# Maxima over partitions through two TensorE turns, and the quantised network with GpSimd in its slots

## The chip, the cores and the metric

One core of a Trainium2 chip. The metric is the device time of one execution in microseconds (us); lower is better. The engines are TensorE (PE in the profile; PEld is its weight load), VectorE (DVE), ScalarE (ACT), GpSimd (POOL) and SyncE (SP, which issues the DMAs). GpSimd can't read PSUM.

## The reference

32 samples of 114 rows (37 image patches with a class token, 77 words) and 256 columns in float32, called h. Five steps follow on each other:

```
h = concat(patch embedding, word embedding)
h = h + attention0(layernorm(h))      # 16 heads of 16, causal
h = h + experts(layernorm(h))         # top 4 of 64 small experts, silu, x + out * scale
h = h + attention1(layernorm(h))      # 16 heads of 64, causal
h = h + quant_ffn(layernorm(h))
```

The last step is what the change is mostly about:

```
def act_fake_quant(x, clip):          # one scale for the whole tensor
    scale = sigmoid(clip) * max(abs(x)) / 127
    return clip(round(x / scale), -128, 127) * scale
def weight_fake_quant(w):             # one scale per row
    scale = max(abs(w), axis=1) / 127
    return clip(round(w / scale), -128, 127) * scale
xq = act_fake_quant(x, clip_x)
gate = xq @ wq(w_gate).T ; up = xq @ wq(w_up).T        # 704 columns each
a  = act_fake_quant(silu(gate) * up, clip_down)
out = a @ wq(w_down).T
```

Both activations have one scale for the whole tensor, so all of x must be known before the first gate product and all of silu(gate) * up before the first down product.

## The kernel before

All of h stays in SBUF as `H` (114 partitions, 32 samples, 256). The work goes in 16 pairs of samples, one slot to a pair; `run_slots` (L62) writes out slot 0 and slot 15 and puts the others in a loop of two slots. Each engine has its own instruction order inside a block; a block ends with a meeting of all engines. The stages are: embedding, first attention, scales of the second attention's weights (`scale_weights`, L155, from 444 us), experts, second attention (to 1415 us), and `quant_ffn` (L1324) in four blocks.

`scale_weights`: VectorE reduces three ranges of weights to one column each (L172), GpSimd takes the maximum over the 128 partitions (`partition_all_reduce`, L197), and VectorE makes powers of two from it (L180 to L192). The next block is that of the experts; in it GpSimd's first instruction is part of the layernorm's root (L341, L343), which takes VectorE's moments (L328, L337), and VectorE's normalised rows (L349) wait for it.

In both attentions ScalarE's exponentials of one pair are eight instructions for each of four groups (L701). In the second one ScalarE's order at the start is: values out of PSUM (L677), exponentials, the turned rows out of PSUM (L661), whose low half (L833 on VectorE) TensorE's next products (L257 to L259) wait for.

`quant_ffn`, first block (`global_scale(0, ...)`, L1368 on): VectorE reduces the 16 maxima of the pairs (L1375), GpSimd makes the two sigmoids (L1399 to L1403) and the maximum over the partitions (L1405), VectorE makes the scale, its reciprocal and the scales of the gate and up rows (L1380 to L1385).

Second block, gate/up. For a pair: ScalarE scales and rounds the rows by adding 12582912 (`round_rows`, L1514, 512 elements), VectorE takes that off again and clips in two passes (`quantize`, L1433 and L1437, bf16), TensorE turns the rows into one PSUM bank (`turn`, L1475, four bf16 turns), ScalarE copies them out (`copy_out`, L1507), and TensorE multiplies them with six tiles of weights, for gate and up, two k each: 24 products of 228 columns (`gate_up`, L1487), each tile in a bank of its own. ScalarE takes silu of a gate (L1522), VectorE multiplies it with the up half (`product`, L1442), and a tile's bank is free again after that product. VectorE also reduces the six tiles of the pair before to one maximum (`absmax`, L1448). The orders in slot p: TensorE: tiles 0 to 3, turn of pair p+1, tiles 4 and 5. ScalarE: silu 0, rounding of p+1, silu 1 to 4, copy of p+1, silu 5. VectorE: products 0 and 1, the two rounding passes of p+1, product 2, absmax of p-1, products 3 to 5. GpSimd has one memset of the last tile's unused partitions (L1424), which VectorE waits for ahead of its first rounding.

Third block (`global_scale(1, ...)`): the same for silu(gate) * up, and then a 256 column row of down scales, spread over all partitions with two diagonal tiles (L1389), a product with ones (L1412) and a copy (L1392).

Fourth block, down: for each sample ScalarE rounds the 684 columns of six tiles (L1591), VectorE clips them in two passes (L1552, L1558), TensorE makes six products of 256 columns into one of two banks (L1605), the last of them over 64 partitions, VectorE multiplies with the down scales (L1563) and adds h (L1568), and SyncE writes the sample out (L1618). TensorE waits for the addition of two samples before.

## Time and profile before

| | |
|---|---|
| median of three runs | 1583.91 us (1583.81 to 1584.89) |
| the profiled execution | 1584.31 us |
| its span, first to last instruction | 1582.5 us |
| TensorE products / weight loads | 1389.2 us (88%) / 1183.9 us (75%) |
| VectorE | 1078.6 us (68%), 2471 instructions |
| ScalarE | 967.7 us (61%), 3419 instructions |
| GpSimd | 401.8 us (25%), 444 instructions |
| mean granted TensorE clock | 0.925 of full speed |

A share is an average over stages that differ. Spans of products overlap, since they are pipelined, so a TensorE that is shown as busy throughout may still run at half its clock; the granted clock is shown for each stretch. A wait names the instruction that came last; "issue" as a releaser means that the profile shows nothing that the engine waited for.

### The profile page before, as it was taken

To read this page: it belongs to the slowest core of one execution; us is meant where nothing else is said; L and a number is where in the kernel's file an instruction comes from. 1 tells how busy PE (TensorE), PEld (TensorE's weight loads), DVE (VectorE), ACT (ScalarE), POOL (GpSimd) and SP (SyncE) were. 2 spreads that over 40 slices of the span, in tenths; PEclk is the share of its full clock that TensorE was granted. 3 is DMA by queue.
4 is the path that set the end of the run, shared out by engine and by line. 5 is a ranking of instruction groups with operands and counts; after the bars stand their busy time and mean duration, and the time that the engine had idled before them with its cause. 6 is when DMAs were issued, how large, how long until landed. Compare 5 with 4: busy or idle time off the path is not lost. (4 is left out here: it accounts for less than half of the span.)

```text
span 1582.5 us, 40751 instructions
## 1 busy us (share of the span) xinstructions
PE 1389.2 (88%) x14506; PEld 1183.9 (75%) x14506; DVE 1078.6 (68%) x2471; ACT 967.7 (61%) x3419; POOL 401.8 (25%) x444
## 2 busy tenths in 40 slices
PE   3509999999929999999998899999999999956669
PEld 2407888888719999999997788888888888844445
DVE  5407888888627877777775566667767676636887
ACT  1107999999815544544443677777767767725654
POOL 5603444444411111221220132222322222220000
PEclk9759999999959999999999999999999999977865
DMA  6210001100000000000000000000000000000002
GB/s 213 91 45 15 28 27 33 33 27 27 1 14 8 14 13 7 13 13 7 13 7 1 1 2 2 0 0 0 0 0 0 0 0 0 0 1 0 0 24 71
DMA packets 17380, 29.69 MB, mean 19 GB/s; under 512 B 2737, under 2 KB 7919, under 8 KB 17330
## 3 DMA queue, kind: packets, MB, share of 16 engines
q1 hardware_dynamic: 15794, 26.50, 5.4%
q0 software_dynamic: 1536, 2.53, 0.6%
q8 instruction: 30, 0.49, 0.1%
q14 instruction: 20, 0.16, 0.0%
HBM read 24.07 MB, written 3.74 MB: 18 GB/s over the span
## 5 line engine op out<-in xcount | busy, mean ns | idle before, releaser
L1131 ACT ACTIVATE f_silu<-f_psD 128x228 f32<-128x228 f32 x256 | 92.2, 360 | 189.7 <-PE f_psD L259 188.3
L799 DVE TENSOR_REDUCE a_rmax<-a_psS 114x8 f32<-114x912 f32 x128 | 141.7, 1107 | 78.7 <-PE a_psS L506 76.1
L701 ACT ACTIVATE a_E<-a_E,a_exp_scale 114x114 f32<-114x114 f32 x512 | 191.6, 382 | 0.4 <-DVE a_E L805 0.4
L773 POOL TENSOR_TENSOR a_E<-a_E,a_rinv 114x912 f32<-114x912 f32 x64 | 109.3, 1710 | 285.8 <-DVE a_rinv L813 285.8
L833 DVE TENSOR_TENSOR a_qkT_low<-a_psM,a_qkT_high 128x456 f16<-128x456 f32 (+1 forms) x192 | 118.7, 625 | 63.0 <-ACT a_qkT_high L667 53.1
L1248 DVE TENSOR_TENSOR f_hid<-f_silu,f_psW 128x228 f32<-128x228 f32 x256 | 99.8, 390 | 82.2 <-ACT f_silu L1131 65.1
L701 ACT ACTIVATE f_x<-f_x 114x114 f32<-114x114 f32 x512 | 144.1, 290 | 0.0
L257 PE MATMUL f_psU<-f_late_high,f_hid_high 128*114 128x256 bf16 x512 | 141.6, 277 | 0.4 <-DVE H L1268 0.3
L257 PE MATMUL a_psM<-a_xT_high,a_late_high 128*128 128x228 f16 x512 | 136.6, 267 | 4.6 <-DVE a_xT_low L833 4.6
L259 PE MATMUL f_psU<-f_late_high,f_hid_low 128*114 128x256 bf16 x512 | 139.5, 273 | 0.0
L258 PE MATMUL f_psU<-f_late_low,f_hid_high 128*114 128x256 bf16 x512 | 139.5, 273 | 0.0
L773 POOL TENSOR_TENSOR f_x<-f_x,a_rinv 114x912 f32<-114x912 f32 x64 | 108.8, 1710 | 119.6 <-DVE a_rinv L813 119.6
L257 PE MATMUL f_psD<-f_xT_high,f_late_high 128*128 128x228 bf16 x512 | 134.9, 264 | 2.0 <-ACT f_wT L1116 0.5
L259 PE MATMUL a_psM<-a_xT_high,a_late_low 128*128 128x228 f16 x512 | 135.3, 264 | 0.0
L258 PE MATMUL a_psM<-a_xT_low,a_late_high 128*128 128x228 f16 x512 | 135.1, 264 | 0.0
L259 PE MATMUL f_psD<-f_xT_high,f_late_low 128*128 128x228 bf16 x512 | 133.9, 261 | 0.0
L258 PE MATMUL f_psD<-f_xT_low,f_late_high 128*128 128x228 bf16 x512 | 133.7, 261 | 0.0
L693 ACT ACTIVATE a_pT<-a_psT 114x912 f32<-114x912 f32 x128 | 118.2, 924 | 20.4 <-PE a_psT L518 20.0
L667 ACT ACTIVATE a_qkT_high<-a_psM 128x456 f16<-128x456 f32 (+1 forms) x160 | 85.6, 547 | 69.1 <-PE a_psM L259 63.0
L833 DVE TENSOR_TENSOR a_oT_low<-a_psM,a_oT_high 128x228 bf16<-128x228 f32 (+1 forms) x128 | 64.4, 503 | 68.5 <-ACT a_oT_high L685 58.8
L568 PE MATMUL a_psM<-a_pT,a_v 114*32 114x114 f32 (+1 forms) x2048 | 103.7, 269 | 4.8 <-ACT a_pT L693 4.8
L1254 DVE TENSOR_TENSOR f_hid_low<-f_hid,f_hid_high 128x228 bf16<-128x228 f32 x256 | 100.0, 391 | 0.2 <-ACT f_hid_high L1124 0.2
(240 smaller groups left out, 4225.6 us busy)
## 6 DMA issues: line engine op xcount, KB each, us to landing
a_next_piece<-f_late_dram SPq DMA_DIRECT2D x16, 256.0 KB, 2.8
a_after_piece<-a_late_dram SPq DMA_DIRECT2D x16, 256.0 KB, 3.0
f_next_piece<-a_late_dram SPq DMA_DIRECT2D x16, 256.0 KB, 2.7
f_x<-patches_dram SPq DMA_DIRECT2D x11, 333.0 KB, 5.3
out_dram<-H SPq DMA_DIRECT2D x32, 114.0 KB
H<-tok_rows SPq DMA_DIRECT2D x32, 37.0 KB
raw_f_gate<-f_gate_dram SPq DMA_DIRECT2D x1, 768.0 KB, 4.2
raw_f_up<-f_up_dram SPq DMA_DIRECT2D x1, 768.0 KB, 5.7
```

What stands on the lines that cost most here:

```text
L257: pe.matmul(out, ah, bh, start=start, stop=False, skip_group_check=True)
L258: pe.matmul(out, ah, bl, start=False, stop=False, skip_group_check=True)
L259: return pe.matmul(out, al, bh, start=False, stop=stop, skip_group_check=True)
L568: m = pe.matmul(bank[g * ROW:(g + 1) * ROW, b * S:(b + 1) * S], v[q.p0 % 2][d // 2][0:S, HPT * tile + row // ROW, :], pT[d % 2][0:S, 4 * e ...
L693: act.activation(pT[d % 2][0:S], psT[0:S, :, 0:S], ACT.Copy).then_inc(pT_done, 1)
L701: m = act.activation(E[d][0:S, n, :], E[d][0:S, n, :], ACT.Exp, scale=scale, accum_out=rsum[d][0:S, n:n + 1])
L773: pool.tensor_tensor(E[d][0:S], E[d][0:S], rinv[d][0:S, :].unsqueeze(2).to_broadcast([S, 8, S]), ALU.mult).then_inc(scaled, 1)
L799: dve.tensor_reduce(rmax[d % 2][0:S, :], psS[0:S, :, 0:S], AX.X, ALU.max).then_inc(max_done, 1)
L833: dve.tensor_tensor(low, bank[:, 0:width], high, ALU.subtract).then_inc(copied[k], 1)
L1131: act.activation(act_s[j % 2][:].rearrange("p s k -> p (s k)"), psD[j % 2][:, 0:PAIR], ACT.Silu).then_inc(silu_done, 1)
L1248: dve.tensor_tensor(hid[j % 2][:].rearrange("p s k -> p (s k)"), act_s[k][:].rearrange("p s k -> p (s k)"), psW[k][:, 0:PAIR], ALU.mult).t ...
L1254: dve.tensor_tensor(low, hid[j % 2][:].rearrange("p s k -> p (s k)"), high, ALU.subtract).then_inc(hid_low, 1)
```

## The change

- `run_slots` gets a number of slots that are written out at the end (`tail`, 1 as before; 3 in the gate/up block).
- Both places where GpSimd reduced over partitions, three uses in all, do it now so: TensorE turns the columns of maxima into rows, VectorE reduces each row to one number and copies it 128 times, TensorE turns that back. A product with ones, the diagonal tiles and the copy of the down scales move from the third block to the first two; the second factor of the down scales is applied in `rescale`.
- The sigmoids are made in `scale_weights`.
- One ScalarE instruction on a single column (Exp or Silu) stands at the start of both attentions, of the experts and in the first block of `quant_ffn`, so that ScalarE loads its table there.
- Gate/up block: the rows stay float32 and are turned as such. GpSimd multiplies with 1/scale, adds 12582912 and takes the minimum, and takes the maximum, for the pair two ahead; pair 0 is done by VectorE. The 12582912 is taken off in ScalarE's copy of the turned rows. For tile 2 ScalarE copies the up half out of PSUM with its scale (`up_copy`) and GpSimd multiplies it with silu. `sg` has a buffer for each tile, so the silu waits for no VectorE product but, in tile 2, for GpSimd's. The turn stands after tile 2.
- Down block: VectorE's addition goes; `rescale` writes to SBUF, GpSimd adds it to h, TensorE waits for `rescale`, and SyncE for GpSimd.

```diff
+            dve.wait_ge(row_done, 1)
+            dve.tensor_reduce(top[:, 0:1], rows[0:3, :], AX.X, ALU.max).then_inc(step, 1)
+            dve.wait_ge(step, 3)
+            dve.tensor_copy(toprow[:, :], top[:, 0:1].to_broadcast([3, P])).then_inc(step, 1)
+            dve.wait_ge(all_done, 1)
+            dve.tensor_tensor(all_max[:], whole[:, 0:3], least[:], ALU.max).then_inc(step, 1)
...
+        @block.tensor
+        def _(pe):
+            pe.wait_ge(own_done, 3)
+            pe.transpose(rows[0:3, :], own_max[:, 0:3], c["ident"][:, :]).then_inc(row_done, 1)
+            pe.wait_ge(step, 4)
+            pe.transpose(whole[:, 0:3], toprow[0:3, :], c["ident"][0:3, 0:3]).then_inc(all_done, 1)
...
+            act.activation(rsum[0][:, 0:1], c["eps"][:, 0:1], ACT.Exp)
...
+            act.activation(act_s[0][:, 0, 0:1], c["eps"][:, 0:1], ACT.Silu)
...
+                dve.tensor_reduce(own[0:npart, k:k + 1], parts, AX.X, ALU.max).then_inc(own_done, 1)
                 if k == 0:
+                    dve.memset(unround[:], -ROUND)
+                    dve.memset(pause[:], 0.0)
                     for h in range(KC):
+                        dve.tensor_scalar(diag[:, h, :], ident[:], wscale[:, 2 * ITILES + h:2 * ITILES + h + 1], None,
+                                          ALU.mult).then_inc(diag_done, 1)
+                dve.wait_ge(turned, 2 * k + 1)
+                dve.tensor_reduce(top[0:1, k:k + 1], bank[6][0:1, 0:npart], AX.X, ALU.max).then_inc(own_done, 1)
+                dve.wait_ge(own_done, 4 * k + 2)
+                dve.tensor_copy(toprow[0:1, :], top[0:1, k:k + 1].to_broadcast([1, P])).then_inc(own_done, 1)
+                dve.wait_ge(turned, 2 * k + 2)
+                dve.tensor_scalar(qs[:, k:k + 1], bank[7][:, 0:1], sigma[:, k:k + 1], 1.0 / QMAX, ALU.mult,
+                                  ALU.mult).then_inc(own_done, 1)
+                dve.wait_ge(own_done, 4 * k + 4)
+                dve.reciprocal(qr[:, k:k + 1], qs[:, k:k + 1])
                 if k == 0:
+                    dve.tensor_scalar(gsc[:], wscale[:, 0:2 * ITILES], qs[:, 0:1], None, ALU.mult)
 
             @block.tensor
             def _(pe):
+                pe.wait_ge(own_done, 4 * k + 1)
+                pe.transpose(bank[6][0:1, 0:npart], own[0:npart, k:k + 1], ident[0:npart, 0:npart]).then_inc(turned, 1)
+                pe.wait_ge(own_done, 4 * k + 3)
+                pe.transpose(bank[7][:, 0:1], toprow[0:1, :], ident[0:1, 0:1]).then_inc(turned, 1)
+
+            if k == 0:
+                @block.scalar
+                def _(act):
+                    act.activation(y[0][:, 0:1], c["eps"][:, 0:1], ACT.Silu)
+
+    global_scale(0, xabs[0:S, :], S)
...
+            def divide(q):
+                if not (q.first or q.p0 == 1 and q.i is None):
+                    pool.wait_ge(xT_filled, q.val(1, -1))
+                pool.tensor_tensor(xr[q.p0 % 2][0:S], pair_of(xs, q), spread(qr[0:S, 0:1]), ALU.mult).then_inc(xr_done, 1)
+            def clip(q):
+                x = xr[q.p0 % 2][0:S]
+                pool.tensor_scalar(x, x, ROUND, ROUND + QMAX, ALU.add, ALU.min).then_inc(xr_done, 1)
+                pool.wait_ge(xr_done, q.val(2, 2))
+                pool.tensor_tensor(pause[:, 1:2], pause[:, 0:1], pause[:, 0:1], ALU.mult)
+                pool.tensor_scalar(x, x, ROUND - QMAX - 1.0, None, ALU.max).then_inc(xq_done, 1)
+            def product(p):
+                pool.wait_ge(sg_done, p.val(M, AT_POOL + 1))
+                pool.wait_ge(ups_done, p.val(1, 1))
+                if ahead(p, 2):
+                    pool.wait_ge(xr_done, p.shift(2).val(2, 1))
+                pool.tensor_tensor(a[:, AT_POOL, columns(p)], ups[p.p0 % 2][:].rearrange("p s k -> p (s k)"),
+                                   sg[AT_POOL][:].rearrange("p s k -> p (s k)"), ALU.mult).then_inc(apool_done, 1)
+            pool.memset(a[IROWS[-1]:P, ITILES - 1, :], 0.0).then_inc(apool_done, 1)
+            pool.wait_ge(apool_done, 1)
+            pool.wait_ge(xq_done, 1)
+            divide(Pair(1))
+            pool.wait_ge(xr_done, 3)
+            clip(Pair(1))
+            def slot(p):
+                if ahead(p, 2):
+                    divide(p.shift(2))
+                product(p)
+                if ahead(p, 2):
+                    clip(p.shift(2))
+            run_slots(pool, slot, 3)
...
+            x = xr[0][0:S]
+            dve.tensor_tensor(x, xs[0:S, 0:2, :], qr[0:S, 0:1].unsqueeze(2).to_broadcast([S, 2, D]), ALU.mult).then_inc(xr_done, 1)
+            dve.wait_ge(xr_done, 1)
+            dve.tensor_scalar(x, x, ROUND, ROUND + QMAX, ALU.add, ALU.min).then_inc(xr_done, 1)
+            dve.wait_ge(xr_done, 2)
+            dve.tensor_scalar(x, x, ROUND - QMAX - 1.0, None, ALU.max).then_inc(xq_done, 1)
+            dve.wait_ge(spread_done, 1)
+            dve.tensor_copy(downscale[:], bank[6][:, 0:D]).then_inc(diag_done, 1)
+            dve.wait_ge(apool_done, 1)
+                product(p, 0)
+                product(p, 1)
+                if not p.first:
+                    absmax(p.shift(-1))
+                product(p, 3)
+                product(p, 4)
+                product(p, 5)
+            run_slots(dve, slot, 3)
...
+                        m = pe.transpose(bank[k][:, (2 * kc + s) * S:(2 * kc + s + 1) * S],
+                                         xr[k][0:S, s, kc * P:(kc + 1) * P], ident[0:S, 0:S])
@@ -1481,7 +1524,12 @@
+                    if m == AT_POOL:
+                        pe.wait_ge(ups_done, p.val(1, 0))
+                    else:
+                        pe.wait_ge(a_done, p.val(len(ON_DVE), ON_DVE.index(m) + 1 - len(ON_DVE)))
+                elif m == 4:
+                    pe.wait_ge(diag_done, KC + 1)
@@ -1490,52 +1538,53 @@
+            pe.matmul(bank[6][:, 0:D], c["ones"][:, :], diag[:].rearrange("p h k -> p (h k)"), start=True,
+                      stop=True).then_inc(spread_done, 1)
+                    if m == 2 and ahead(p, 1):
+            run_slots(pe, slot, 3)
+            def silu(p, m):
+                r = IROWS[m]
+                act.wait_ge(gu_done, p.val(M, m + 1))
+                act.activation(sg[m][0:r].rearrange("p s k -> p (s k)"), bank[2 + m][0:r, 0:PAIR],
+                               ACT.Silu, scale=gsc[0:r, m:m + 1]).then_inc(sg_done, 1)
+            def up_copy(p):
+                if not (p.first or p.p0 == 1 and p.i is None):
+                    act.wait_ge(apool_done, p.val(1, 0))
+                act.activation(ups[p.p0 % 2][:].rearrange("p s k -> p (s k)"), bank[2 + AT_POOL][:, PAIR:2 * PAIR], ACT.Identity,
+                               scale=gsc[:, ITILES + AT_POOL:ITILES + AT_POOL + 1]).then_inc(ups_done, 1)
+                act.activation(xqT[k][:].rearrange("p c s k -> p (c s k)"), bank[k][:, 0:2 * PAIR], ACT.Identity,
+                               bias=unround[:, 0:1]).then_inc(xT_copied, 1)
+                    if m == AT_POOL and not p.first:
+                        act.wait_ge(apool_done, p.val(1, 1))
+                    if m == AT_POOL:
+                        up_copy(p)
+                    if m == 4 and ahead(p, 1):
+            run_slots(act, slot, 3)
+    global_scale(1, aabs[:], P)
...
-                dve.tensor_tensor(bank[s][0:S, 0:D], bank[s][0:S, 0:D], downscale[0:S, :], ALU.mult).then_inc(step_done, 1)
-            def residual(p, s):
-                dve.wait_ge(step_done, p.val(2, s + 1))
-                h = rows_of(H, p, s)
-                dve.tensor_tensor(h, h, bank[s][0:S, 0:D], ALU.add).then_inc(h_done, 1)
+                dve.wait_ge(h_done, p.val(2, s + 1))
+                dve.scalar_tensor_tensor(y[s][0:S, :], bank[s][0:S, 0:D], qs[0:S, 1:2], downscale[0:S, :], ALU.mult,
+                                         ALU.mult).then_inc(step_done, 1)
@@ -1573,13 +1619,23 @@
-                    if not p.first:
-                        residual(p.shift(-1), s)
-                residual(Pair(NPAIR - 1), s)
+        @block.gpsimd
+        def _(pool):
+            for s in range(2):
+                pool.memset(y[s][0:S, :], 0.0).then_inc(h_done, 1)
+            def slot(p):
+                for s in range(2):
+                    pool.wait_ge(step_done, p.val(2, s + 1))
+                    h = rows_of(H, p, s)
+                    pool.tensor_tensor(h, h, y[s][0:S, :], ALU.add).then_inc(h_done, 1)
+            run_slots(pool, slot)
@@ -1599,7 +1655,7 @@
-                        pe.wait_ge(h_done, p.val(2, s - 1))
+                        pe.wait_ge(step_done, p.val(2, s - 1))
@@ -1612,7 +1668,7 @@
-                    sp.wait_ge(h_done, p.val(2, s + 1))
+                    sp.wait_ge(h_done, p.val(2, s + 3))
```

## Rows read from the trace of the kernel before

**Rows 1.** The chain that ended last, in order of time: start us, us, what.

```profile
1526.41 52.46 PE f_ps L1605 x192
...
1579.36 0.42 DVE H L1568
```

**Rows 2.** Stretches: us, PE, PEld, DVE, ACT, POOL busy (x), PEclk, DMA share, GB/s.

```profile
1440.00:1460.00 20.00, 14.03 (x107) 10.24 (x108) 16.35 (x32) 12.08 (x29) 0.00 (x0) 0.83 0.00 0
...
1530.00:1540.00 10.00, 10.00 (x39) 6.63 (x38) 8.82 (x26) 5.93 (x7) 0.00 (x0) 0.50 0.24 70
...
1519.00:1520.00 1.00, 0.00 (x0) 0.00 (x0) 1.00 (x1) 0.00 (x0) 0.00 (x0) 0.57 0.00 0
```

**Rows 3.** Waits of the gate/up stage, 1441 to 1514 us: us in total, times, longest.

```profile
PE f_ps L1475 <- DVE f_xq L1437: 18.1, 13, 1.9
```

**Rows 4.** Timeline of gate/up slots: start us, us, engine line op, count [idle before <-releaser].

```profile
1441.17 0.54 ACT L1507 ACTIVATE f_xqT<-f_ps 128x456 bf16<-128x456 bf16 x1
...
1481.16 1.74 PE L1487 MATMUL f_ps<-f_xqT,f_guT 128*128 128x228 bf16 x16 [0.55 <-ACT f_xqT L1507]
...
1484.80 0.37 PE L1475 MATMUL f_ps<-identb,f_xq 114*128 114x114 bf16 x4 [1.89 <-DVE f_xq L1437]
...
1485.60 0.45 ACT L1522 ACTIVATE f_sg<-f_ps,f_gsc 128x228 f32<-128x228 f32 x1 [1.58 <-PE f_ps L1487]
1485.95 0.54 ACT L1507 ACTIVATE f_xqT<-f_ps 128x456 bf16<-128x456 bf16 x1
...
1513.31 0.54 ACT L1507 ACTIVATE f_xqT<-f_ps 128x456 bf16<-128x456 bf16 x1
```

**Rows 5.** Timeline around the first maximum and the start of the experts.

```profile
444.08 0.29 DVE L172 TENSOR_REDUCE wmax<-a_range 128x1 f32<-128x8 f32 x3 [0.32 <-PEq L473]
...
450.04 0.38 POOL L197 PARTITION_ALL_REDUCE wmax_all<-wmax  x1 [13.32 <-issue]
...
452.72 0.25 DVE L337 BATCH_NORM_AGGREGATE f_mv<-f_stats 114x2 f32<-114x6 f32 x2
...
459.88 0.18 POOL L341 TENSOR_TENSOR f_vareps<-f_mv,eps 114x2 f32<-114x2 f32 x1 [9.46 <-issue]
```

**Rows 6.** Timeline around the second maximum and the start of gate/up.

```profile
1415.61 0.17 DVE L1375 TENSOR_REDUCE f_gcol<-f_absmax 114x1 f32<-114x16 f32 x1
...
1423.05 0.38 POOL L1405 PARTITION_ALL_REDUCE f_gtmp<-f_gcol  x1 [5.95 <-issue]
...
1424.29 3.13 POOL L1424 MEMSET f_a<- 64x3648 f32 x1 [0.86 <-POOLq L1368]
...
1429.47 3.22 PE L1487 MATMUL f_ps<-f_xqT,f_guT 128*128 128x228 bf16 x16 [0.64 <-ACT f_xqT L1507]
```

**Rows 7.** Timeline around the third maximum.

```profile
1518.84 1.58 DVE L1448 TENSOR_REDUCE f_aabs<-f_a 128x1 f32<-128x1368 f32 x1
...
1522.49 1.22 PE L1412 MATMUL f_ps<-f_diag,ones 128*128 128x256 f32 x2 [5.93 <-DVE f_diag L1389]
...
1524.48 4.39 ACT L1591 ACTIVATE f_ar<-f_a,round,f_qr 128x684 f32<-128x684 f32 x5 [7.43 <-PEq L1368]
```

**Rows 8.** Timeline of the second attention's start, of DVE, ACT and PE.

```profile
882.72 1.11 DVE L805 TENSOR_TENSOR a_E<-a_psS,a_rmax 114x912 f32<-114x912 f32 x1
...
883.62 1.28 ACT L701 ACT_TABLE_LOAD   x1
...
889.61 0.35 PE L257 MATMUL a_psM<-a_xT_high,a_late_high 128*128 128x228 f16 x1 [3.65 <-DVE a_xT_low L833]
```

**Rows 9.** Groups of GpSimd instructions: xcount | busy us, mean ns | idle before.

```profile
L773 POOL TENSOR_TENSOR a_E<-a_E,a_rinv 114x912 f32<-114x912 f32 x64 | 109.3, 1710 | 285.8 <-DVE a_rinv L813 285.8
...
L300 POOL TENSOR_SCALAR_AFFINE_SELECT sel<-sel 128x2048 bf16<-128x2048 bf16 x2 | 4.8, 2400 | 0.1
```

**Rows 10.** Timeline: four f32 turns, clock at 1.00 and at 0.50.

```profile
885.35 0.61 PE L536 MATMUL a_psM<-ident,a_xn 114*128 114x114 f32 x4
...
461.71 1.02 PE L1040 MATMUL f_psM<-ident,f_xn 114*128 114x114 f32 x4 [18.42 <-DVE f_xn L349]
```

More of the change, by code:

```diff
@@ L59, in shift, with run_slots @@
         return Pair(self.p0 + n, self.i)
-def run_slots(eng, slot):
+def run_slots(eng, slot, tail=1):
     slot(Pair(0))
-    with eng.Fori(0, (NPAIR - 2) // 2) as i:
+    with eng.Fori(0, (NPAIR - 1 - tail) // 2) as i:
         slot(Pair(1, i))
         slot(Pair(2, i))
-    slot(Pair(NPAIR - 1))
+    for n in range(NPAIR - tail, NPAIR):
+        slot(Pair(n))
 def rows_of(H, p, s):
@@ L164, in scale_weights @@
     undo = sb("wundo", [P, 3], F32)
-    step, reduced = sem("wscale_step"), sem("wscale_reduced")
+    sig = sb("sig", [P, 3, 2], F32)
+    rows, whole = psum("wmax_rows", [P, P], F32), psum("wmax_whole", [P, 4], F32)
+    step, own_done, row_done, all_done, sig_step = (sem("wscale_" + n) for n in ("step", "own", "row", "all", "sig"))
     kinds = list(A1_PIECES.values())
@@ L187, in _ @@
             dve.tensor_scalar(undo[:].bitcast(I32), exps[:], float(-TOP_EXP * ONE_EXP), None, ALU.add).then_inc(step, 1)
[L188 removed]
+            dve.wait_ge(step, 8)
             for k, (a, b) in enumerate(kinds):
@@ L1333, in quant_ffn @@
     diag = sb(name + "diag", [P, KC, P], F32)
-    xq = [sb(name + f"xq{k}", [P, 2, D], BF16) for k in range(2)]
-    xr = sb(name + "xr", [P, 2, D], F32)
-    xc = sb(name + "xc", [P, 2, D], BF16)
+    xr = [sb(name + f"xr{k}", [P, 2, D], F32) for k in range(2)]
     xqT = [sb(name + f"xqT{k}", [P, KC, 2, S], BF16) for k in range(2)]
-    sg = [sb(name + f"sg{k}", [P, 2, S], F32) for k in range(3)]
+    unround = sb(name + "unround", [P, 1], F32)
+    pause = sb(name + "pause", [P, 2], F32)
+    ups = [sb(name + f"ups{k}", [P, 2, S], F32) for k in range(2)]
+    sg = [sb(name + f"sg{m}", [P, 2, S], F32) for m in range(ITILES)]
     a = sb(name + "a", [P, ITILES, B * S], F32)
@@ L1357, in columns @@
         return bass.ds(n, PAIR) if not isinstance(n, int) else slice(n, n + PAIR)
-    step_sem = sem(name + "scale_step")
-    gcol = sb(name + "gcol", [P, 2], F32)
-    gtmp = sb(name + "gtmp", [P, 2], F32)
-    sigma = sb(name + "sigma", [P, 2], F32)
+    own_done, turned = sem(name + "own_done"), sem(name + "own_turned")
+    own = sb(name + "own", [P, 2], F32)
+    top = sb(name + "top", [P, 2], F32)
+    toprow = sb(name + "toprow", [P, P], F32)
     qs = sb(name + "qs", [P, 2], F32)
@@ L1418, in quant_ffn, with ahead, spread @@
+    global_scale(0, xabs[0:S, :], S)
     with nc.Block() as block:
         M = ITILES
+        AT_POOL, ON_DVE = 2, (0, 1, 3, 4, 5)
+        def ahead(p, n):
+            return p.i is not None or p.p0 + n < NPAIR
         @block.gpsimd
         def _(pool):
-            pool.memset(a[IROWS[-1]:P, ITILES - 1, :], 0.0).then_inc(pad_done, 1)
+            def spread(column):
+                return column.unsqueeze(2).to_broadcast([S, 2, D])
+            def divide(q):
[28 more added lines that the diff above has]
+            run_slots(pool, slot, 3)
@@ L1446, in absmax @@
             def absmax(p):
-                dve.wait_ge(a_done, p.val(M, M))
+                dve.wait_ge(apool_done, p.val(1, 2))
+                dve.wait_ge(a_done, p.val(len(ON_DVE), len(ON_DVE)))
                 dve.tensor_reduce(cell(aabs, p), a[:, :, columns(p)], AX.XY, ALU.max,
-                                  apply_absolute_value=True).then_inc(aabs_done, 1)
-            dve.wait_ge(pad_done, 1)
-            quantize(Pair(0))
-            def slot(p):
-                for m in range(M):
-                    product(p, m)
-                    if m == 1 and not p.last:
-                        quantize(p.shift(1))
-                    if m == 2 and not p.first:
-                        absmax(p.shift(-1))
@@ L1496, in slot @@
                     gate_up(p, m)
-                    if m == 3 and not p.last:
+                    if m == 2 and ahead(p, 1):
                         turn(p.shift(1))
-            run_slots(pe, slot)
+            run_slots(pe, slot, 3)
         @block.scalar
         def _(act):
+            def silu(p, m):
+                r = IROWS[m]
+                act.wait_ge(gu_done, p.val(M, m + 1))
[6 more added lines that the diff above has]
+                               scale=gsc[:, ITILES + AT_POOL:ITILES + AT_POOL + 1]).then_inc(ups_done, 1)
             def copy_out(q):
@@ L1529, in slot @@
                 for m in range(M):
+                    if m == AT_POOL and not p.first:
+                        act.wait_ge(apool_done, p.val(1, 1))
                     silu(p, m)
-                    if m == 0 and not p.last:
-                        round_rows(p.shift(1))
-                    if m == 4 and not p.last:
+                    if m == AT_POOL:
+                        up_copy(p)
+                    if m == 4 and ahead(p, 1):
                         copy_out(p.shift(1))
-            run_slots(act, slot)
-    global_scale(1, aabs[:].unsqueeze(1), P)
+            run_slots(act, slot, 3)
+    global_scale(1, aabs[:], P)
     with nc.Block() as block:
@@ L1637, in program @@
             "guT": sb("f1_guT", [P, 2, KC, INNER], BF16), "dT": sb("f1_dT", [P, ITILES, D], BF16),
-            "scale": sb("f1_scale", [P, 2 * ITILES + KC], F32), "clip": sb("f1_clip", [P, 2], F32),
+            "scale": sb("f1_scale", [P, 2 * ITILES + KC], F32), "clip": sb("f1_clip", [P, 2], F32), "sigma": sb("f1_sigma", [P, 2], F32),
         }
```

112 lines of the change are left out of this document (24 added, 88 removed).

## The prediction

> **What bounds the kernel now.** I read the chain of waits first, then the stage table, then the timelines of the three places where a maximum is taken over all partitions, and then one slot of the gate/up stage.
>
> The chain [rows 1] is 52.46 us of TensorE, 192 products without a gap. So the whole down stage of the quantised network is TensorE's: 52.46 / 32 = 1.64 us a sample. The stage table [rows 2] says why it is so slow: TensorE is busy 10.00 of 10.00 us there at a granted clock of 0.50 (1.2 GHz), while VectorE has 8.82 us of work, 1.45 us a sample.
>
> The gate/up stage is another matter. TensorE works 14.03 of 20 us, VectorE 16.35, ScalarE 12.08, and the copies of the turned rows come every (1513.31 - 1441.17) / 13 = 5.55 us [rows 2, 4]. Its waits [rows 3] name the cause: TensorE waits 18.1 us in 13 slots for the rounded rows of the next pair, 1.4 us a slot. One slot [rows 4]: products from 1481.16, four gate/up groups done by 1482.9, then nothing until the turn at 1484.80, because VectorE rounds after two products and ScalarE's rounding pass; then silu at 1485.60, copy at 1485.95 for 0.54, and the next slot starts 0.1 later. 3.64 + 0.80 + 0.35 + 0.54 + 0.13 = 5.46 us. It is a loop of dependences, with no engine full.
>
> Between the stages the engines stand still. At 444 us the maximum of the weights takes 450.04 + 0.38 - 444.37 = 6.05 us, and GpSimd's next ordinary instruction, whose input was ready at 452.97, starts only at 459.88, with "issue" as its releaser [rows 5]. At 1415.6 the next one takes until 1423.43 [rows 6]. The third, near 1521, is inside a gap of 4.06 us [rows 7].
>
> **The change, part by part.** The sum is made against the profiled execution, 1584.31 us (span 1582.5), 0.4 us above the median of 1583.91.
>
> *First maximum (444 us).* The GpSimd reduction goes; two f32 turns, a reduction and a copy on VectorE come. A lone cold turn: four took 1.02 us [rows 10], 0.26 each; alone with its latency I take 0.45 (ends 0.26 and 1.02). A tiny VectorE reduction is 0.17 [rows 6], its copy the same. 2 x 0.45 + 2 x 0.17 + 0.2 for hand-overs = 1.45 instead of 6.05: 4.6 saved. The added reciprocal costs 0.1; the exponential and the other sigmoid steps run on GpSimd beside it. The late start at 459.88 goes too: 459.88 - 453.02 = 6.85. I take it to be the way back from the reduction's code, since the idle time is "issue" before and behind that instruction alone. Sum 11.4, ends 4.5 (the way back stays) and 11.9.
> The Trainium skill (GPSIMD Engine Reference, Instruction dispatch) gives about 6 us for the first call of freshly loaded code, with nothing visible in the profile. The 5.95 us of idle "issue" before the second reduction agree [rows 6]; the page has no price for the way back, and by it alone the gain here would be 6.85 less and the time 1548.
>
> *Exponential's table early.* In the second attention VectorE's first scores are ready at 883.83, ScalarE loads a table from 883.62 to 884.90, and TensorE starts 1.0 us late behind it, at 889.61 after 3.65 idle us [rows 8]. Loaded at the start of the stage, beside TensorE's first products, it saves 1.0. Up to 3.4 if the shorter gap keeps the clock from falling; at least 0. The other early loads: before the experts the silu waited for TensorE anyway, 0; the one ahead of the gate/up stage lies beside the maximum.
>
> *Second maximum.* From 1415.61 to the next block at 1424.29 it is 8.7 us [rows 6]. After: reduction 0.17; two diagonal tiles and memsets 0.75 while TensorE turns; reduction 0.17, copy 0.2, turn 0.45, three small scale steps 0.65, block change 0.3 = 2.65. Saved 6.05 (ends 5 and 6.5).
>
> *Head of the gate/up stage.* Before, VectorE waits behind a 3.13 us memset, and products start 5.2 us after the block [rows 6]. After: three VectorE passes over 512 elements, 1.7 with waits; a cold f32 turn 1.05; then the ones product, some 1.2 (1.22 beside the third maximum [rows 7]; ScalarE's copy now lies under it): 3.95. Saved 1.25 (ends 0 and 2).
>
> *Slots.* ScalarE's pass (0.80), VectorE's two rounding passes and one product leave. GpSimd gets a divide, two clips, a tiny product and one of six gate products; ScalarE a copy of 228 (0.36); the turn is f32, 0.61 warm [rows 10]. The rounded rows are made two pairs ahead, so the turn waits for nothing. The loop is then: three gate/up groups 12 x 0.109 = 1.30 (sixteen products took 1.74 in [rows 4]), turn 0.61, one group 0.43, last group with latency 0.60, silu 0.35, copy 0.54, hand-over 0.13 = 3.96. I take 4.0. Work per slot of the others: VectorE 16.35 / 20 x 5.55 = 4.54, less 0.42 + 0.29 - overlap 0.05 and less 0.39 = 3.5; ScalarE 12.08 / 20 x 5.55 = 3.35 - 0.80 + 0.36 = 2.9; TensorE 24 x 0.109 + 0.61 = 3.2. The tight one is GpSimd. Two-input rate: 1.71 us for 912 elements, 1.87 ns each [rows 9], so divide (512) 0.96 to 1.15, product (228) 0.5. One-input: 2.40 us for 2048, 1.17 ns each [rows 9], so a clip is 0.6 to 0.75; as dear as two inputs, 1.15. 1.05 + 0.55 + 2 x 0.7 + 0.2 + waits 0.3 = 3.5, upper end 4.6, lower end 3.1. What stands behind it: ScalarE's third silu of the next pair waits for the GpSimd product, VectorE's maximum as well, so above 4.0 GpSimd sets the slot.
> The Trainium skill (GPSIMD Engine Reference, Elementwise: side-by-side cycle accounting) counts 2.6 cycles an element for two inputs and calls VectorE the engine for such work. An estimate from its figure is 4.4 us a slot, with a total of 1547. The trace's 1.87 ns is under its 2.17.
>
> The stage: before, 1429.47 to 1520.42, 90.95 us. After: slot 0 cold 6.1 (twenty products at 0.19, turn 1.05, silu, copy; GpSimd's pair 1 is ready at about 6.1 us after the block, when the turn wants it), slot 1 4.8, thirteen at 4.0 = 52.0, the last, in which VectorE runs out, 6.1. That is 69.0; saved 21.95 (ends: slots of 3.8, 24.5; of 4.6, 14).
>
> *Third maximum.* The 4.06 us from 1520.42 to 1524.48 [rows 7] hold block changes, scale steps, two diagonal tiles, a product and a copy; the reduction itself is 0.35 here. The tiles and the product have moved to the first of the two places. After: 0.35 + 0.17 + 0.45 + 0.4 + 0.45 + 0.4 + 0.3 = 2.6. Saved 1.45 (ends 0.5 and 2).
>
> *Down stage.* VectorE loses the addition (0.41 with 0.08 overlap: 1.45 to 1.1 a sample), GpSimd adds 256 elements in 0.5 to 0.65, and TensorE's wait for the bank comes a step earlier. All this lies beside TensorE's 1.64 us, which does not change: nothing saved. The clock was 1.00 when the gate/up stage ended and had fallen within 3 us of idle time, in the microsecond from 1519 [rows 2]; after the change some 7 us still lie between the last gate/up product and the first down product, with two tiny turns in them, so the stage begins cold and, its pattern being the same, stays cold. At the end the last addition is on the path: 0.42 on VectorE [rows 1] becomes about 0.6 plus a hand-over: 0.25 lost.
>
> Sum: 11.4 + 1.0 + 6.05 + 1.25 + 21.95 + 1.45 - 0.25 = 42.85. 1584.3 - 42.85 = 1541.5.
>
> **Rivals.**
> *GpSimd becomes the bound of the slots.* For: 3.5 of 4.0 us is my own count, one-input prices come from bf16 instructions, and every wait inside adds. Against: its product of a pair is wanted only a slot later. Price 13 x 0.6 = 8: 1549.5.
> *The way back stays.* If the idle time at 453 to 459.9 belongs to something else than the reduction: +6.85, 1548. Against: no other GpSimd instruction of that form has such idle time ahead.
> *The clock is high in the down stage.* If the stage started warm, TensorE would need about 0.9 a sample and VectorE's 1.1 to 1.2 with waits would set it: 32 x 0.44 = 14 less, 1527. Against: 50 us of unbroken products at 0.50 in the trace, and the gap before.
> *Slower than before.* GpSimd and VectorE hold each other up in the slots (both work on SBUF all the time now): GpSimd's product is late, ScalarE's third silu waits in front of everything else of its queue, and TensorE for both. The other gains are 20.9 us, so it decides from a slot of 5.55 + 20.9 / 13 = 7.15 us, twice my count for GpSimd; at 7.4 the time is 1587. Against: GpSimd's 1.71 us is steady in 64 instructions beside a busy VectorE.
>
> **How the numbers follow.** Forecast 0.61, GpSimd as bound 0.25, way back 0.05, warm down stage 0.07, slower 0.02. The forecast's own ends are 1536 and 1546; with GpSimd's upper end and some friction the range reaches 1553, and 1534 below; the warm case stays out. Measurement tells 0.2% (3 us) from no change. Faster 0.97, same 0.01, slower 0.02.
>
> **What would show it.** No GpSimd idle "issue" of microseconds behind 435 us; experts' first GpSimd instruction within 0.1 us of its input; copies of turned rows 3.9 to 4.2 us apart and TensorE's turn waiting for nothing; GpSimd's clips at 0.6 to 0.75 us; 52.5 us for the 192 down products at 0.50, with VectorE waiting more. The forecast is wrong if the copies are over 4.5 us apart, or if the down stage differs from 52.5 by over 2 us.

## The result and the profile after

The changed kernel takes 1558.43 us (median of 4, 1558.27 to 1559.22) where the kernel before took 1584.4 on the same chip: ratio 0.9832 [0.9817, 0.9848], a gain of 26 us. The forecast was 1541.5 with a range of 1534 to 1553. Direction right, size wrong by 17 us, and the time lies outside the range. The two spans are 1582.5 and 1557.1, 25.4 apart, and that difference can be laid out completely along landmarks of the two timelines:

| stretch | before | after | gain | forecast |
|---|---|---|---|---|
| start to the first reduction of weight maxima | 444.08 | 437.28 | 6.8 | 0 |
| from there to the experts' first GpSimd instruction | 15.80 | 4.22 | 11.6 | 11.4 |
| experts and second attention | 955.7 | 954.6 | 1.1 | 1.0 |
| second maximum, to the next block | 8.68 | 2.28 | 6.4 | 6.05 |
| head of gate/up, to its first product | 5.18 | 5.69 | -0.5 | 1.25 |
| gate/up stage | 90.95 | 91.97 | -1.0 | 21.95 |
| third maximum | 4.06 | 2.54 | 1.5 | 1.45 |
| down stage and end | 58.0 | 58.5 | -0.4 | -0.25 |

Five rows came as forecast within half a microsecond. One failed by 23 us, the head by 1.8, and the first row was not foreseen. The third row's 1.1 us is less than this stretch varies between profiles: it took from 951.45 to 956.82 us in the changed kernel and the eleven made from it below, which have the same instructions there. What the early table did is read from its place instead: TensorE's wait there was 3.65 us [rows 8] and is now 2.60.

```profile
871.84 0.35 PE L273 MATMUL a_psM<-a_xT_high,a_late_high 128*128 128x228 f16 x1 [2.60 <-DVE a_xT_low L850]
```

First maximum, after (timeline: start us, us, engine line op; lines are those of the changed kernel). It answers to [rows 5].

```profile
437.28 0.29 DVE L176 TENSOR_REDUCE wmax<-a_range 128x1 f32<-128x8 f32 x3 [0.33 <-PEq L489]
...
437.63 0.27 PE L203 MATMUL wmax_rows<-ident,wmax 128*3 128x128 f32 x1 [1.13 <-DVE wmax L176]
...
438.52 0.26 PE L205 MATMUL wmax_whole<-ident,wmax_row 3*128 3x3 f32 x1 [0.62 <-DVE wmax_row L182]
...
441.16 0.25 DVE L353 BATCH_NORM_AGGREGATE f_mv<-f_stats 114x2 f32<-114x6 f32 x2
441.50 0.19 POOL L357 TENSOR_TENSOR f_vareps<-f_mv,eps 114x2 f32<-114x2 f32 x1 [2.82 <-DVE f_mv L353]
```

A lone turn is 0.27 us, and GpSimd starts 0.09 after its input: the releaser is VectorE's aggregate, no longer "issue".

Second maximum and head, after. It answers to [rows 6].

```profile
1396.15 0.17 DVE L1389 TENSOR_REDUCE f_own<-f_absmax 114x1 f32<-114x16 f32 x1 [0.31 <-PEq L489]
...
1398.43 3.13 POOL L1456 MEMSET f_a<- 64x3648 f32 x1 [4.08 <-POOLq L1386]
1398.47 0.69 DVE L1488 TENSOR_TENSOR f_xr<-f_x,f_qr 114x512 f32<-114x512 f32 x1 [0.30 <-PEq L1386]
1399.19 2.65 DVE L1490 TENSOR_SCALAR f_xr<-f_xr 114x512 f32<-114x512 f32 x1
1401.88 0.43 DVE L1492 TENSOR_SCALAR f_xr<-f_xr 114x512 f32<-114x512 f32 x1
...
1404.12 2.46 PE L1535 MATMUL f_ps<-f_xqT,f_guT 128*128 128x228 bf16 x12
```

Two instructions of one shape on VectorE take 2.65 and 0.43 us. The long one ends at 1401.84, 0.28 us after GpSimd's memset (1398.43 + 3.13 = 1401.56).

GpSimd in the gate/up stage, groups of 1415 to 1480 us (xcount | busy us, mean ns | idle before), and below them the third and the fifteenth copy of turned rows, which answer to those of [rows 4].

```profile
L1443 POOL TENSOR_SCALAR f_xr<-f_xr 114x512 f32<-114x512 f32 x12 | 23.2, 1932 | 1.0
L1446 POOL TENSOR_SCALAR f_xr<-f_xr 114x512 f32<-114x512 f32 x11 | 16.4, 1492 | 0.7
L1439 POOL TENSOR_TENSOR f_xr<-f_x,f_qr 114x512 f32<-114x512 f32 x11 | 11.4, 1039 | 0.0
L1453 POOL TENSOR_TENSOR f_a<-f_ups,f_sg 128x228 f32 x11 | 7.3, 667 | 2.1 <-POOL f_xr L1439 2.1
L1445 POOL TENSOR_TENSOR f_pause<-f_pause 128x1 f32<-128x1 f32 x12 | 2.3, 193 | 1.0
```

```profile
1414.91 0.63 ACT L1570 ACTIVATE f_xqT<-f_ps,f_unround 128x456 bf16<-128x456 f32 x1
...
1483.53 0.63 ACT L1570 ACTIVATE f_xqT<-f_ps,f_unround 128x456 bf16<-128x456 f32 x1
```

(1483.53 - 1414.91) / 12 = 5.72 us a slot, against 5.55 before. GpSimd's five instructions are 1.04 + 0.67 + 1.93 + 0.19 + 1.49 = 5.32, and 0.40 lies between them. Of the 3.4 us for the two clips the forecast had 1.4.

The wait that replaced [rows 3] (us in total, times, longest; 1416 to 1488 us), and two stretches that answer to [rows 2].

```profile
PE f_ps L1518 <- POOL f_xr L1446: 19.2, 13, 1.9
```

```profile
1440.00:1460.00 20.00, 12.43 (x90) 9.62 (x91) 12.98 (x21) 10.63 (x26) 18.47 (x18) 0.88 0.00 0
1510.00:1520.00 10.00, 10.00 (x38) 6.59 (x37) 6.93 (x19) 5.79 (x7) 6.57 (x7) 0.50 0.25 72
```

TensorE waited 18.1 us in 13 slots for VectorE's rounded rows; it now waits 19.2 us in 13 slots for GpSimd's. VectorE fell from 16.35 to 12.98 of 20 us, as meant, and GpSimd is busy 18.47 of 20: it is the bound. In the down stage TensorE is full at 0.50, as before; only VectorE has less.

The chain of the down stage (start us, us, what) answers to [rows 1]; it follows the last sample but one, 186 products, and the 192 together end at 1553.01, 52.45 us after their start; the start of the first pass (ScalarE) to [rows 7].

```profile
1500.56 50.82 PE f_ps L1661 x186
...
1551.97 0.72 POOL H L1636
```

```profile
1498.63 1.80 ACT L1647 ACTIVATE f_ar<-f_a,round,f_qr 128x684 f32<-128x684 f32 x2 [5.48 <-PEq L1386]
```

Last, a stretch that the prediction did not look at: GpSimd's constants at the start, before the change and after.

```profile
15.13 0.18 POOL L285 IOTA iota<- 128x64 f32 x1 [11.59 <-issue]
```

```profile
3.61 0.18 POOL L301 IOTA iota<- 128x64 f32 x1
```

The 11.59 us of idle "issue" at 3.5 us into the kernel are gone, and 6.8 of them arrive at the first maximum.

### The profile page after: what moved, and what is told of

Read it like the earlier page. It is cut to its first block and busy times, and to the rows that moved or that the text cites. A ratio compares the mean times of both kernels' runs of the same rounds, so it can differ in the third digit from the quotient of the medians.

```text
span 1557.1 us, 40752 instructions
## 1 busy us (share of the span) xinstructions
PE 1388.8 (89%) x14512; PEld 1185.3 (76%) x14512; DVE 1057.3 (68%) x2399; ACT 964.9 (62%) x3423; POOL 512.8 (33%) x550
```

## Experiments

Theory G: the gate/up stage gained nothing because GpSimd's instructions cost far more than counted, and GpSimd bounds the slot. Rival P: they are slow because VectorE works beside them and holds them up. Rival L: the slot is a longer loop, in which GpSimd only waits.

**e1: the old gate/up block, everything else of the change.** The block of the kernel before (VectorE rounds, ScalarE passes) is put back.

> The kernel after with the gate/up block of the kernel before (ScalarE and VectorE round, VectorE makes all six products, bf16 turns); all else of the change stays. Theory G (GpSimd is what sets the new slots: 1.04 + 0.67 + 1.93 + 0.19 + 1.49 and hand-overs = 5.7 us, where the old slot was 5.55): the new slots bring nothing, so the time is that of the kernel after or 1 to 2 us less, 1556.5 to 1558.5. Rival S (the new slots gain and something else, such as the head of the stage, eats it): 1565 or more.

Measured 1557.1, ratio 0.9819 [0.98, 0.9838], beside 0.9832 for the whole change. The new gate/up block brings nothing; the 26 us are all from elsewhere.

**e2: without GpSimd's last clip** (rows below the lower limit stay unclipped).

```
-  pool.tensor_tensor(pause[:, 1:2], pause[:, 0:1], pause[:, 0:1], ALU.mult)
-  pool.tensor_scalar(x, x, ROUND - QMAX - 1.0, None, ALU.max).then_inc(xq_done, 1)
+  pool.tensor_tensor(pause[:, 1:2], pause[:, 0:1], pause[:, 0:1], ALU.mult).then_inc(xq_done, 1)
```

> The kernel after without GpSimd's second clip (the lower bound -128 of the rounded rows is left out, so part of the computation is missing). Theory G: GpSimd's slot falls from 5.70 to 4.2 us, the stage follows it: 13 x 1.5 = 19 to 20 us less than after, 1539. Rival L (the slot is set by the loop through TensorE and ScalarE or by VectorE, and GpSimd only waits in it): no change, 1558. Rival P (GpSimd's 1.93 and 1.49 us are time in which VectorE holds the port, so that one clip less makes the other longer): between, 1548 or more, with a first clip well over 1.93.

Measured 1535.73, ratio 0.9686 [0.967, 0.9702]. 1.49 us less work on GpSimd took 5.72 - 4.19 = 1.53 off the slot (third to fifteenth copy again): G, and L falls. The first clip stayed at 1.92 us. In the changed kernel one at 1403.59 had taken 1.95 with VectorE idle beside it but for one copy of 0.42 us. P falls.

**e3: ScalarE divides and rounds, GpSimd only clips, with one instruction.** The turn and the copy also go one and two tiles earlier.

```
-  pool.tensor_scalar(x, x, ROUND, ROUND + QMAX, ALU.add, ALU.min).then_inc(xr_done, 1)
...
-  pool.tensor_scalar(x, x, ROUND - QMAX - 1.0, None, ALU.max).then_inc(xq_done, 1)
+  pool.tensor_scalar(x, x, ROUND + QMAX, ROUND - QMAX - 1.0, ALU.min, ALU.max).then_inc(xq_done, 1)
...
+  act.activation(xr[q.p0 % 2][0:S], pair_of(xs, q), ACT.Identity, bias=c["round"][0:S, 0:1],
+                 scale=qr[0:S, 0:1]).then_inc(xr_done, 1)
```

> The kernel after with the division and the rounding on ScalarE again (one pass, 0.80 us, two pairs ahead), one GpSimd instruction for both clips, the product of tile 2 still on GpSimd, the turn after tile 1 and ScalarE's copy after tile 2. Theory G: GpSimd has 1.93 + 0.67 + 0.19 + hand-overs = 3.1 us a slot, ScalarE 3.7 and TensorE's loop about 4.0; slots of 4.1 to 4.4, 1539 to 1543. Rival L: no change, 1557 to 1558. If a GpSimd instruction costs by its two operations rather than by its operands, the clip is 1.9; if the add was the dear one, less.

Measured 1527.7, ratio 0.9631 [0.9615, 0.9647], slots of 3.58 us: 11 us under the lower of theory G's two times. The reason is in GpSimd's group (1415 to 1450 us), and the new bound in the stretch behind it:

```profile
L1441 POOL TENSOR_SCALAR f_xr<-f_xr 114x512 f32<-114x512 f32 x10 | 6.1, 614 | 0.7
```

```profile
1430.00:1440.00 10.00, 8.37 (x80) 7.19 (x79) 9.58 (x18) 10.00 (x27) 3.71 (x8) 1.00 0.00 0
```

The one clip, which does the work of two, takes 0.61 us, where G had 1.93: less than half of either. ScalarE is now full (10.00 of 10) and VectorE nearly so.

**e7, e8, e10: the price of the form.** The changed kernel, only GpSimd's clips written differently; values are the same.

```
changed  (add, min)        then (max)
e7       (add, min)        then (min, max)
e8       (add)             then (min, max)
e10      tensor_tensor add of a broadcast column, then (min, max)
```

> The changed kernel with the second clip (max with an immediate, no second operation, 1.49 us) written as (min, max), the form that took 0.61 us in the kernel where ScalarE rounds. Its values are the same. Theory K (the price follows the kind of operations): the second clip takes 0.6, the slot 4.85, the 16 slots 13 us less: 1545. Rival O (GpSimd's clips were slow because of what ran beside them or of the data they found, and 0.61 belongs to the other kernel's order): the second clip stays at 1.5 and the time at 1558.

> As the kernel before this one, and the first clip without its minimum: an addition alone, with the (min, max) form behind it. Theory K1 (it is the addition that is slow, 1.9 us): no gain over the (min, max) form alone, 1545. Theory K2 (it is the mixed pair of operations that is slow, and a single operation costs what the single max did): 1.5, 0.4 us a slot less, 1539. Theory K3 (an addition is as cheap as the pair of clips): 0.6, and GpSimd's slot is 3.2 us, under VectorE's 3.8: 1528.

> The changed kernel with GpSimd's two clips written as an addition of a broadcast column (tensor_tensor) and a (min, max) tensor_scalar. Theory K (the price follows the form; a tensor_tensor of 114x512 f32 takes 1.04 here, whatever it computes): GpSimd's slot 3.95 us, 1533. Rival T (an addition costs 1.5 in this form too): 1540, as with the addition as a tensor_scalar.

GpSimd's two groups in each, e7, e8, e10:

```profile
L1443 POOL TENSOR_SCALAR f_xr<-f_xr 114x512 f32<-114x512 f32 x13 | 25.0, 1922 | 0.0
...
L1446 POOL TENSOR_SCALAR f_xr<-f_xr 114x512 f32<-114x512 f32 x13 | 8.0, 612 | 0.9
```

```profile
L1443 POOL TENSOR_SCALAR f_xr<-f_xr 114x512 f32<-114x512 f32 x12 | 17.9, 1491 | 0.0
...
L1446 POOL TENSOR_SCALAR f_xr<-f_xr 114x512 f32<-114x512 f32 x13 | 8.0, 614 | 0.9
```

```profile
L1443 POOL TENSOR_TENSOR f_xr<-f_xr,round 114x512 f32<-114x512 f32 x12 | 12.5, 1040 | 0.0
...
L1446 POOL TENSOR_SCALAR f_xr<-f_xr 114x512 f32<-114x512 f32 x11 | 6.8, 615 | 0.7
```

| kernel | GpSimd's sum a slot | slot | us | ratio |
|---|---|---|---|---|
| changed | 5.32 | 5.72 | 1558.43 | 0.9832 [0.9817, 0.9848] |
| e7 | 4.43 | 4.82 | 1546.47 | 0.9756 [0.974, 0.9772] |
| e8 | 4.01 | 4.40 | 1540.26 | 0.9721 [0.9705, 0.9737] |
| e10 | 3.56 | 3.95 | 1531.41 | 0.966 [0.9644, 0.9676] |

Slot = sum + 0.39 to 0.40 every time, so GpSimd is the bound in all four, and the price hangs on the form, that is, on the kind and pair of operations: for 114x512 f32, (min, max) 0.61, tensor_tensor 1.04, a single add or max 1.49, (add, min) 1.93. That is theory K and, of e8's three, K2. e10 computes what the change computes, on the same engines, and its slot of 3.95 us is about the 4.0 that was forecast.

**e5: the first maximum by GpSimd's reduction again** (both sigmoids stay on GpSimd).

> The changed kernel with one thing put back: the first maximum goes over the partitions by GpSimd's partition_all_reduce again (both sigmoids stay on GpSimd). Theory C (the program that holds such a reduction pays for its code three times): the first GpSimd instruction of the span waits some 11.6 us again, which gives back the 6.8 us that the start lost; the reduction 4.6 us; the way back before the next GpSimd operation 6.85 us; in all +18.3: 1577. Rival D (the start got shorter for another reason, such as the constants made on GpSimd or the tables' order): the start stays as it is in the changed kernel and only the first maximum gives back 11.5: 1570.

Measured 1570.76, ratio 0.9912 [0.9895, 0.9929]: 12.3 us more than the changed kernel, as rival D had it; theory C was wrong.

```profile
3.85 0.19 POOL L295 IOTA iota<- 128x64 f32 x1 [0.30 <-issue]
...
445.19 0.38 POOL L207 PARTITION_ALL_REDUCE wmax_all<-wmax  x1 [5.61 <-issue]
...
455.33 0.18 POOL L351 TENSOR_TENSOR f_vareps<-f_mv,eps 114x2 f32<-114x2 f32 x1 [9.76 <-issue]
```

The reduction and its way back return, as the prediction had read them; the wait at 3.5 us does not, although the kernel holds a reduction again. So the cause that D leaves open had to be looked for. What e5 lacks is a reduction as GpSimd's last instruction. In the kernel before, the third maximum was that.

**e9: the kernel before, with one tiny GpSimd instruction behind the last reduction.**

```
+  @block.gpsimd
+  def _(pool):
+      pool.tensor_tensor(gtmp[:, 0:1], gcol[:, 0:1], gcol[:, 1:2], ALU.add)
```

> The kernel before, with one tiny GpSimd tensor_tensor added in the down block, behind the last partition reduction, where GpSimd has nothing else to do. Theory W (the 11.6 us that GpSimd's IOTA waits at the start of the kernel before are the way back from a reduction that was the last GpSimd operation of the execution before it; the added operation pays it off the path): the IOTA starts at 3.6 to 3.9 us instead of 15.1 and the time falls by 6.8 to 1578.8. Rival V (the start depends on something else of the changed program): the start and the 1585.6 us stay.

Measured 1577.71, ratio 0.9952 [0.9935, 0.9968]: 7.6 us for one instruction that computes nothing.

```profile
3.83 0.19 POOL L285 IOTA iota<- 128x64 f32 x1 [0.29 <-issue]
```

```profile
1514.50 0.35 POOL L1405 PARTITION_ALL_REDUCE f_gtmp<-f_gcol  x1 [93.21 <-DVE f_sigma L1377]
1524.99 0.18 POOL L1613 TENSOR_TENSOR f_gtmp<-f_gcol 128x1 f32<-128x1 f32 x1 [10.13 <-issue]
```

The added instruction waits 10.13 us around the start of the down stage, where nothing waits for it, and the wait at 3.5 us is gone. That this one instruction decides is shown. The explanation of W fits it: each execution ended with the reduction's code in place, and the next paid the way back; what lies between two executions no trace shows. A memset is no such instruction: in the kernel before, the memset at 1424.29 followed the second reduction within a microsecond [rows 6], the third reduction came behind it without a wait of this kind (at 1521.14, 0.03 us after VectorE's last input), and at the start fourteen memsets ran one behind the other, to 3.54, before the IOTA waited.

**e6: the pad memset in the scale block.**

```
-  pool.memset(a[IROWS[-1]:P, ITILES - 1, :], 0.0).then_inc(apool_done, 1)      # head of the gate/up block
...
+  pool.memset(a[IROWS[-1]:P, ITILES - 1, :], 0.0).then_inc(apool_done, 1)      # first scale block
```

> The changed kernel with GpSimd's memset of the pad rows moved from the head of the gate/up block into the first scale's block. Theory L (the memset held VectorE's clip of the first pair off): the tensor_scalar of 512 elements takes 0.43 us instead of 2.65, the head falls from 5.7 to 3.5 us and GpSimd starts its own first divide 3 us earlier: -1.5 to -2.2, 1556.6. Rival N (VectorE's long tensor_scalar has another cause, such as its first use after the turn): it stays at 2.6 and the time at 1558.4.

Measured 1561.06, ratio 0.9842 [0.9826, 0.9859], which overlaps the change's own interval: no gain, where theory L (e6's own, of the memset) had expected 1.5 to 2.2 us.

```profile
1398.94 3.13 POOL L1418 MEMSET f_a<- 64x3648 f32 x1 [1.75 <-POOLq L489]
...
1399.09 3.07 DVE L1394 TENSOR_SCALAR f_diag<-ident,f_scale 128x128 f32<-128x128 f32 x1
...
1404.58 0.43 DVE L1493 TENSOR_SCALAR f_xr<-f_xr 114x512 f32<-114x512 f32 x1
```

Theory L is right about the cause: the clip is 0.43 again. But the memset now holds up the diagonal tile (3.07 instead of 0.28), and the stall has moved instead of going: from the second maximum to the first product it is 8.30 us here and 7.97 in the changed kernel. The Trainium skill (SBUF — State Buffer, Who interferes with whom) says that the two engines share one port pair, that whoever issues first keeps it for its whole instruction, and that tensor_scalar is among the forms that can want it. The trace agrees: in both kernels the memset had started first, 0.76 and 0.15 us ahead, and VectorE's instruction ended 0.28 and 0.09 us after it.

**e4: the sixth down product over all 128 partitions,** its spare weights zero, so that all six products have one shape.

```
-  x = pe.matmul(bank[s][0:S, 0:D], aq[s][0:r, m, :], dT[0:r, m, :], start=(m == 0),
+  x = pe.matmul(bank[s][0:S, 0:D], aq[s][:, m, :], dT[:, m, :], start=(m == 0),
...
+  dve.memset(f1["dT"][IROWS[-1]:P, ITILES - 1, :], 0.0)
```

> The kernel after with the sixth down product over 128 partitions instead of 64 (the other 64 are zero on both sides; one small memset more at the start). Theory T (in the down stage TensorE sets the 1.64 us a sample, 0.36 of it is the change of shape around the 64-partition product, and the holes this leaves are why the clock stays at 0.50): 6 x 0.213 = 1.28 us a sample at 0.50, 11.5 us less, 1547; and with no holes left the clock rises, VectorE's 1.15 to 1.25 sets the sample, 13 to 15 us less, 1544. Rival H (the 0.36 us are the hand-over between samples or VectorE's clips): no change, 1558.

Measured 1551.19, ratio 0.9784 [0.9767, 0.98]: 7 us better than the change, and 4 and 7 us above the two times of theory T. The start of its down stage:

```profile
1499.77 5.38 PE L1660 MATMUL f_ps<-f_dT,f_aq 128*114 128x256 bf16 x24 [2.67 <-DVE f_aq L1607]
1505.32 0.86 PE L1660 MATMUL f_ps<-f_dT,f_aq 128*114 128x256 bf16 x6 [0.17 <-DVE f_aq L1607]
```

```profile
1500.00:1505.00 5.00, 5.00 (x24) 4.52 (x23) 4.71 (x11) 3.42 (x5) 1.50 (x2) 0.52 0.08 23
1505.00:1510.00 5.00, 3.34 (x26) 2.46 (x24) 5.00 (x12) 3.59 (x4) 3.68 (x4) 1.00 0.23 70
```

Twenty-four products, four samples, take 5.38 us almost wholly at 0.50: about 1.3 us a sample, where the stage before and the changed one had 1.64 at the same clock. So the 0.3 us and more a sample between them belong to the product of another shape, as T said. And the clock rises just before 1505, while TensorE has worked without a gap since 1499.77.

Its steady down stage, and VectorE's two lengths of one clip between GpSimd's additions:

```profile
1515.00:1535.00 20.00, 12.52 (x88) 9.08 (x89) 20.00 (x43) 13.57 (x15) 13.32 (x15) 1.00 0.27 82
```

```profile
1519.20 1.86 POOL L1636 TENSOR_TENSOR H<-H,f_y 114x256 f32 x2 [0.95 <-DVE f_y L1613]
...
1520.39 1.03 DVE L1601 TENSOR_SCALAR f_ac<-f_ar 128x684 bf16<-128x684 f32 x1
...
1521.99 0.50 DVE L1601 TENSOR_SCALAR f_ac<-f_ar 128x684 bf16<-128x684 f32 x1
1522.02 1.84 POOL L1636 TENSOR_TENSOR H<-H,f_y 114x256 f32 x2 [0.96 <-DVE f_y L1613]
```

The granted clock is 1.00 where it was 0.50 and TensorE has holes; VectorE is full at 1.40 us a sample. Its clip takes 1.03 when it starts while GpSimd's additions run (1519.20 to 1521.06, two of them), and 0.50 when it starts first, here 0.03 us ahead of the next two. That fits the same rule of the Trainium skill (SBUF — State Buffer, Who interferes with whom), by which the one that issues first keeps the ports. VectorE's work that left for GpSimd comes back in part as blocking.

**e11: all of it.** e3, the memset behind GpSimd's first clip, and e4's full rows. **e12** the same, but GpSimd does the rounding in e10's form.

> ScalarE divides and rounds, GpSimd clips with one (min, max), the turn and the copy go earlier, the pad memset stands behind GpSimd's first clip, and the sixth down product has 128 partitions. If the gains add up: 1527.7 for the first part, -2.1 for the memset (VectorE's first clip 0.43 us again), -7.2 for the full rows: 1518. If the memset only moves what it holds up: 1520.5. If the down stage, with the clock at 1.00 from the start, loses more to the shared port: up to 1523.

> As the one before, but GpSimd keeps the whole rounding (multiplication, addition, (min, max)) and ScalarE only copies. Its slot is then GpSimd's 3.95 us against 3.6 where ScalarE rounds: 16 times 0.35 us later, 1523.5. If ScalarE, fully busy there, was what held the slot at 3.6 and GpSimd's gaps close when the turn comes earlier: 3.75, 1520.5.

e11: 1516.97, ratio 0.9568 [0.9552, 0.9584], 41 us better than the change. The gains add up: from the second maximum to the first product it is 5.30 us instead of e3's 7.42, and from ScalarE's first down pass to the end 50.9 instead of 58.4.

e12: 1538.82, ratio 0.9702 [0.9686, 0.9719]; its two expected times missed by 15 and 18 us. Its slots are 4.87 us though GpSimd's sum is 3.56:

```profile
1426.65 0.61 POOL L1446 TENSOR_SCALAR f_xr<-f_xr 114x512 f32<-114x512 f32 x1
...
1427.32 0.61 PE L1519 MATMUL f_ps<-ident,f_xr 114*128 114x114 f32 x4 [1.38 <-POOL f_xr L1446]
...
1428.71 0.44 ACT L1565 ACTIVATE f_ups<-f_ps,f_gsc 128x228 f32<-128x228 f32 x1
...
1429.47 0.66 POOL L1453 TENSOR_TENSOR f_a<-f_ups,f_sg 128x228 f32 x1 [1.09 <-ACT f_ups L1565]
...
1430.10 1.04 POOL L1443 TENSOR_TENSOR f_xr<-f_xr,round 114x512 f32<-114x512 f32 x1
```

The earlier turn, harmless in e3, closes a loop here. TensorE turns the next pair before its third tile and so waits for GpSimd's clip; GpSimd's product waits for that third tile; and the next clip stands behind the product. From clip to clip: clip, turn, tile, silu and copy 2.8 us, then product, addition and pause 2.0. With the turn after the third tile (e10) the loop is open. This is read from the trace; the earlier turn alone was not tried.

## Why the prediction was wrong

*Slots* is the step that failed: "One-input: 2.40 us for 2048, 1.17 ns each [rows 9], so a clip is 0.6 to 0.75; as dear as two inputs, 1.15". The clips took 1.93 and 1.49 us, 2.0 us more together than the 1.4 in the sum and 1.1 over the upper end. The row it rested on was another instruction, an affine select of bf16, and "as dear as two inputs" was taken for a ceiling, for which no row stood. It is none: the two-input addition (e10) is cheaper by 0.45 us than the one-input (e8). What happened was the first rival, and its rule was right ("above 4.0 GpSimd sets the slot"), but it too had the size wrong: 8 us, where the stage came out 23 us longer than forecast. The other terms of the count were near: division 1.04 (1.05), product 0.67 (0.55), pause 0.19 (0.2), waits 0.40 (0.3). With 1.04 and 0.61 in place of the two clips (e10), the slot came out at 3.95 with GpSimd still its bound, so the loop of dependences, forecast at 4.0 us, is no longer than that.

On the two-input price the Trainium skill (GPSIMD Engine Reference, Elementwise: side-by-side cycle accounting) was near: its 2.6 cycles give an estimate of 1.1 us for 512 elements, and the trace has 1.04. The same section gives one price, 1.03 cycles an element, to a loop body of up to two operations; an estimate from it is 0.44 us for 512 elements. Of the one-input forms only (min, max), 0.61 us, is near that; a lone add or max took 1.49 and (add, min) 1.93, so one price for all does not hold here.

*Head*: forecast 1.25 saved, 0.5 lost. The prediction took "three VectorE passes over 512 elements, 1.7 with waits". They took 3.84 (1398.47 to 1402.31), 2.1 more, nearly all in the one that ran beside the memset: by semaphores VectorE no longer waits for it, but it was held up all the same. Against e3, e11 gets 2.1 back with the memset elsewhere.

*Start*: 6.8 us gained, 0 forecast. The prediction looked for idle "issue" only where the change was, and wrote that "no other GpSimd instruction of that form has such idle time ahead". That is true of the form, but the IOTA had 11.59 us of it: e9 shows that it hangs on the third reduction's being GpSimd's last instruction.

*First maximum* 11.6 (11.4), *table* 1.1 (1.0; TensorE's wait there 1.05 less), *second maximum* 6.4 (6.05), *third* 1.5 (1.45), *end* -0.4 (-0.25): right in size, for the first maximum in mechanism too, since e5 brings both waits back, and for the table as far as that wait shows it. In the *down stage* the 52.5 us at 0.50 stayed as forecast. That it stays cold was argued from the gap ahead and the unchanged pattern; e4 parts the two: behind the same gap six equal products start cold (24 of them in 5.4 us) and then have the clock at 1.00. The stage starts cold behind the gap, and in the changed kernel the product of 64 partitions keeps it so.

The misses add up: 42.85 + 6.8 (start) - 22.95 (slots) - 1.75 (head) + 0.45 (the five others) = 25.4.

## What to carry to other kernels

Before work moves to GpSimd, take the price of each instruction from a row of the same operation and form, not only of the same number of inputs; where there is none, the first run should measure it, and a clip pair is best one (min, max). When an engine's instructions sum to within half a microsecond of the loop's period, as GpSimd's did in four kernels here, suspect it as the bound and take work off it to see. Look at the whole kernel for idle "issue" on GpSimd, its first microseconds too, and end a kernel that reduces over partitions on GpSimd with one ordinary instruction (not a memset) where there is time.
